# Low halves of keys and queries: from a TensorE product with a ScalarE copy to one VectorE difference

### What does this kernel compute?

```python
h = embed(x); h = concat([h, txt])            # 32 x 192 x 128
xn = layernorm(h)
Q, K, V = xn @ W_q.T, xn @ W_k.T, xn @ W_v.T  # 8 heads of 16
attn = softmax(Q @ K.T / sqrt(16))
y = (attn @ V) @ W_o.T + xn
h = h + layernorm(y) * gamma + beta
xf = layernorm(h)
gate_vals, idx = top_k(xf @ router_w, 2); gates = softmax(gate_vals)
for e in range(8):
    out += where(idx == e, gates, 0) * layernorm_e(xf + relu(xf @ w1[e] + b1[e]) @ w2[e] + b2[e])
h = h + out
```

### Which lines change?

The low halves are now one VectorE difference: `sbk` less the high halves just written, straight into the planes of the low halves. TensorE's product `take_high`, the matrix `minus` and ScalarE's second copy are gone, and what waited for that copy (the store of the planes, the next tenant of `sbk`) waits for the difference. The lists of TensorE, ScalarE, VectorE, GpSimd and SyncE and the tenants' orders for the banks are laid anew for the attention stage; the expert stage and the final sum are as they were.

```diff
-            def take_high(p):
-                pe.wait_ge(a_hi, p + 1)
-                for i in range(2):
-                    last = pe.matmul(sbk[:, i, 0:COLS], minus[:, :], kq[p % 2][:, 3 * i, :], start=False, stop=True,
-                                     skip_group_check=True)
-                last.then_inc(pe_ng, 1)
...
-            def lo(p):
-                act.wait_ge(pe_ng, p + 1)
-                act.activation(kq[p % 2][:, 1:3, :], sbk[:, :, 0:COLS], ACT.Copy).then_inc(a_lo, 1)
...
+            def lo(p):
+
+                dve.wait_ge(a_hi, p + 1)
+                after_dma(dve, kq_out, p - 2, 2)
+                dve.tensor_tensor(kq[p % 2][:, 1:3, :], sbk[:, :, 0:COLS], kq[p % 2][:, 0:4:3, :], ALU.subtract).then_inc(d_low, 1)
...
-                     "x2tr": (a_x2T,), "log": (d_topi,), "rank": (d_rank, 2), "qk": (a_lo,), "ctr": (d_cn,)}
+                     "x2tr": (a_x2T,), "log": (d_topi,), "rank": (d_rank, 2), "qk": (d_low,), "ctr": (d_cn,)}
...
-                sp.wait_ge(a_lo, p + 1)
+                sp.wait_ge(d_low, p + 1)
...
 S_ORDER = """
-    qk:0 qk:1 qk:2 qk:3 qk:4 qk:5 s0:0 s1:0 s2:0 s3:0 s4:0 s5:0 qk:6 s0:1 s1:1 s2:1 s3:1 s4:1 s5:1 s0:2 s1:2
...
+    qk:0 qk:1 qk:2 qk:3 qk:4 s0:0 s1:0 s2:0 s3:0 s4:0 s5:0 s0:1 s1:1 s2:1 qk:5 s3:1 s4:1 s5:1 s0:2 s1:2 s2:2
...
-            tokens(0); tokens(1); embed(0); tokens(2); embed(1); tokens(3); embed(2); turn_x(0); key_query(0); embed(3)
-            take_high(0); turn_x(1); value(0); tokens(4); key_query(1); value(1); tokens(5); take_high(1); embed(4)
...
+            tokens(0); tokens(1); embed(0); tokens(2); embed(1); turn_x(0); key_query(0); embed(2); value(0); tokens(3)
+            tokens(4); turn_x(1); key_query(1); embed(3); embed(4); value(1); maxima(0, 0); turn_x(2); tokens(5)
...
+            mish4(2); moments1(1); gated1(2); gated2(2); place(2); stats1(2); lo(0); moments1(2); mish1(3); mish2(3)
```

More of the change, by code:

```diff
@@ new lines @@
+    mxtr:0 w3:6 v:3 tok:7 tok:8 xtr:4 v:4 mxtr:1 w3:7 mxtr:2 w3:8 tok:9 xtr:5 tok:10 v:5 w3:9 cntr:0 mxtr:3 o:0
+    w3:10 tok:11 cntr:1 xtr:6 mxtr:4 o:1 x2tr:0 v:6 log:0 cntr:2 w3:11 o:2 rank:0 xtr:7 x2tr:1 v:7 xtr:8 log:1
+    cntr:3 mxtr:5 o:3 rank:1 x2tr:2 log:2 v:8 tok:12 mxtr:6 rank:2 x2tr:3 cntr:4 log:3 w3:12 o:4 xtr:9 rank:3
+    v:9 xtr:10 cntr:5 tok:13 mxtr:7 v:10 o:5 x2tr:4 mxtr:8 log:4 w3:13 xtr:11 rank:4 cntr:6 x2tr:5 v:11 o:6
+    log:5 mxtr:9 xtr:12 rank:5 v:12 tok:14 cntr:7 x2tr:6 mxtr:10 o:7 log:6 w3:14 rank:6 cntr:8 xtr:13 tok:15
@@ L548, in _ @@
[L548 to L557, removed]
@@ new lines, in _ @@
+            xnorm(10); x2t(0); soft(3, 0); vcopy(6); soft(3, 1); soft(3, 2); ct(2); soft(3, 3); gate_exp(0)
+            context(3, 0); soft(3, 4); payload(1); soft(3, 5); xt(7); xnorm(11); soft(4, 0); context(3, 1); hi(7)
+            x2t(1); vcopy(7); xt(8); ct(3); gate_exp(1); hi(8); payload(2); mxt(5); x2t(2); soft(4, 1); soft(4, 2)
+            soft(4, 3); context(4, 0); soft(4, 4); gate_exp(2); soft(4, 5); gexp(12); soft(5, 0); vcopy(8); payload(3)
+            soft(5, 1); mxt(6); context(4, 1); soft(5, 2); soft(5, 3); x2t(3); context(5, 0); soft(5, 4); ct(4)
@@ new lines, in _ @@
+            soft(5, 5); gate_exp(3); soft(6, 0); xt(9); context(5, 1); hi(9); vcopy(9); soft(6, 1); ct(5); xt(10)
+            xnorm(12); soft(6, 2); mxt(7); gexp(13); soft(6, 3); context(6, 0); soft(6, 4); payload(4); hi(10); x2t(4)
+            soft(6, 5); soft(7, 0); vcopy(10); soft(7, 1); mxt(8); context(6, 1); soft(7, 2); xt(11); gate_exp(4)
+            soft(7, 3); payload(5); context(7, 0); soft(7, 4); ct(6); x2t(5); xnorm(13); hi(11); soft(7, 5); soft(8, 0)
+            gate_exp(5); vcopy(11); soft(8, 1); mxt(9); xt(12); context(7, 1); soft(8, 2); gexp(14); soft(8, 3)
@@ new lines, in _ @@
+            context(8, 0); soft(8, 4); ct(7); soft(8, 5); payload(6); hi(12); vcopy(12); context(8, 1); soft(9, 0)
+            x2t(6); mxt(10); soft(9, 1); gate_exp(6); soft(9, 2); soft(9, 3); context(9, 0); soft(9, 4); ct(8); xt(13)
+            soft(9, 5); gexp(15); xnorm(14); hi(13); payload(7); vcopy(13); soft(10, 0); mxt(11); x2t(7); soft(10, 1)
+            context(9, 1); soft(10, 2); soft(10, 3); gate_exp(7); context(10, 0); soft(10, 4); ct(9); soft(10, 5)
+            xt(14); payload(8); hi(14); x2t(8); xnorm(15); vcopy(14); soft(11, 0); context(10, 1); soft(11, 1)
@@ new lines, in _ @@
+            soft(11, 2); mxt(12); soft(11, 3); gate_exp(8); context(11, 0); soft(11, 4); ct(10); xt(15); soft(11, 5)
+            payload(9); hi(15); x2t(9); context(11, 1); soft(12, 0); soft(12, 1); mxt(13); soft(12, 2); vcopy(15)
+            soft(12, 3); gate_exp(9); ct(11); context(12, 0); soft(12, 4); soft(12, 5); payload(10); soft(13, 0)
+            context(12, 1); x2t(10); soft(13, 1); soft(13, 2); gate_exp(10); soft(13, 3); context(13, 0); soft(13, 4)
+            mxt(14); ct(12); soft(13, 5); payload(11); context(13, 1); x2t(11); soft(14, 0); ct(13); soft(14, 1)
@@ L788, in _ @@
-            key_query(4); turn_max(0); maxima(1, 0); turn_x(5); tokens(6); take_high(4); maxima(1, 1); value(4)
-            tokens(7); maxima(1, 2); key_query(5); maxima(1, 3); take_high(5); maxima(1, 4); score(0, 0); embed(6)
-            maxima(1, 5); score(0, 1); maxima(2, 0); score(0, 2); score(0, 3); maxima(2, 1); weigh(0, 0); score(0, 4)
-            maxima(2, 2); score(0, 5); maxima(2, 3); weigh(0, 1); maxima(2, 4); turn_max(1); maxima(2, 5); embed(7)
-            turn_x(6); tokens(8); maxima(3, 0); turn_max(2); key_query(6); maxima(3, 1); value(5); take_high(6)
@@ L793, in _ @@
-            maxima(3, 2); score(1, 0); maxima(3, 3); score(1, 1); maxima(3, 4); embed(8); tokens(9); score(1, 2)
-            turn_context(0); score(1, 3); weigh(1, 0); maxima(3, 5); score(1, 4); maxima(4, 0); score(1, 5)
-            maxima(4, 1); score(2, 0); weigh(1, 1); maxima(4, 2); score(2, 1); maxima(4, 3); turn_max(3); embed(9)
-            turn_c(0); score(2, 2); turn_context(1); project(0); score(2, 3); maxima(4, 4); weigh(2, 0); maxima(4, 5)
-            score(2, 4); turn_c(1); tokens(10); maxima(5, 0); score(2, 5); turn_max(4); project(1); score(3, 0)
@@ L798, in _ @@
-            maxima(5, 1); weigh(2, 1); score(3, 1); maxima(5, 2); score(3, 2); turn_context(2); score(3, 3); weigh(3, 0)
-            turn_x2(0); maxima(5, 3); embed(10); score(3, 4); turn_c(2); route(0); maxima(5, 4); score(3, 5); turn_x(7)
-            project(2); maxima(5, 5); turn_x2(1); score(4, 0); weigh(3, 1); count(0); key_query(7); turn_context(3)
-            turn_max(5); route(1); take_high(7); maxima(6, 0); turn_c(3); value(6); score(4, 1); project(3)
-            maxima(6, 1); score(4, 2); count(1); tokens(11); maxima(6, 2); score(4, 3); weigh(4, 0); maxima(6, 3)
@@ L803, in _ @@
-            score(4, 4); maxima(6, 4); score(4, 5); score(5, 0); turn_x2(2); weigh(4, 1); score(5, 1); route(2)
-            turn_context(4); score(5, 2); embed(11); value(7); turn_x(8); score(5, 3); weigh(5, 0); count(2)
-            maxima(6, 5); score(5, 4); turn_x2(3); maxima(7, 0); score(5, 5); turn_max(6); route(3); maxima(7, 1)
-            key_query(8); turn_c(4); maxima(7, 2); value(8); take_high(8); turn_x(9); maxima(7, 3); count(3); project(4)
-            maxima(7, 4); key_query(9); weigh(5, 1); maxima(7, 5); take_high(9); value(9); tokens(12); score(6, 0)
@@ L808, in _ @@
-            turn_context(5); turn_max(7); turn_x(10); score(6, 1); maxima(8, 0); key_query(10); maxima(8, 1)
-            take_high(10); maxima(8, 2); embed(12); score(6, 2); turn_c(5); value(10); maxima(8, 3); score(6, 3)
-            weigh(6, 0); turn_x2(4); maxima(8, 4); project(5); score(6, 4); maxima(8, 5); score(6, 5); maxima(9, 0)
-            score(7, 0); weigh(6, 1); maxima(9, 1); score(7, 1); maxima(9, 2); turn_max(8); route(4); score(7, 2)
-            turn_x(11); turn_context(6); score(7, 3); weigh(7, 0); key_query(11); turn_x2(5); maxima(9, 3); count(4)
@@ L813, in _ @@
-            take_high(11); turn_c(6); value(11); maxima(9, 4); score(7, 4); project(6); score(7, 5); maxima(9, 5)
-            route(5); score(8, 0); weigh(7, 1); maxima(10, 0); score(8, 1); turn_context(7); score(8, 2); turn_max(9)
-            count(5); score(8, 3); weigh(8, 0); maxima(10, 1); score(8, 4); turn_c(7); tokens(13); maxima(10, 2)
-            score(8, 5); project(7); maxima(10, 3); turn_x(12); score(9, 0); weigh(8, 1); maxima(10, 4); key_query(12)
-            turn_context(8); turn_x2(6); take_high(12); maxima(10, 5); score(9, 1); embed(13); value(12); turn_max(10)
@@ L818, in _ @@
-            maxima(11, 0); score(9, 2); route(6); turn_c(8); tokens(14); maxima(11, 1); score(9, 3); weigh(9, 0)
-            maxima(11, 2); score(9, 4); project(8); maxima(11, 3); score(9, 5); count(6); maxima(11, 4); score(10, 0)
-            weigh(9, 1); score(10, 1); maxima(11, 5); score(10, 2); turn_context(9); score(10, 3); weigh(10, 0)
-            turn_max(11); turn_x2(7); embed(14); maxima(12, 0); score(10, 4); turn_x(13); route(7); turn_c(9)
```

(116 more changed lines are left out.)

195 lines of the change are left out of this document (65 added, 130 removed).

### Where does the old version spend its time?

One profiled execution on the slowest core, in us unless ns is written; L12 is line 12 of the kernel. 1 busy time (PEld: TensorE's weight loads), 2 busy tenths in 40 slices (PEclk: granted clock), 3 DMA queues, 4 the chain that ended last, 5 costly groups with the idle time before them and its releaser, 6 DMA issues.

```text
span 666.0 us, 15558 instructions
## 1 busy us (share of the span) xinstructions
PE 499.3 (75%) x4639; PEld 387.4 (58%) x4639; DVE 439.6 (66%) x1726; ACT 329.3 (49%) x729; POOL 362.9 (54%) x502
## 2 busy tenths in 40 slices
PE   2578768978778788888697412999999999999200
PEld 1455435555535455655365312999999999999200
DVE  7867666856755479776354540577777777777475
ACT  2175547656546367655355200555555555555062
POOL 5341223577723645756537752377777777777600
PEclk9999778988978789897787555999999999999755
DMA  5155754543562212333100156788888888884196
GB/s 132 48 155 159 176 123 111 117 112 98 131 155 85 89 45 56 97 93 103 34 6 30 34 199 185 260 251 278 253 274 260 265 270 260 269 261 165 27 374 172
DMA packets 78691, 103.40 MB, mean 155 GB/s; under 512 B 14526, under 2 KB 61793, under 8 KB 78610
## 3 DMA queue, kind: packets, MB, share of 16 engines
q1 hardware_dynamic: 71970, 89.49, 46.1%
q0 software_dynamic: 6640, 12.94, 5.6%
HBM read 74.06 MB, written 34.91 MB: 164 GB/s over the span
## 4 chain that ended last, share of the span: by engine, by line
PE 48%; SPq 15%; DVE 10%; issue 8%; DMA 8%; ACT 3%; POOL 3%; another core or an unknown queue 3%; POOLq 0%; DVEq 0%; ACTq 0%
PE sbk L852 8%; PE avb L862 7%; PE gen L862 7%; PE mbk L852 7%; SPq L361 5%; SPq L378 3%; DMA stack_d<-kq 3%; SPq L353 3%; DMA stk<-stack_d 3%; PE avb L721 2%; PE avb L724 2%; PE sbk L706 2%; PE gen L845 2%; PE mbk L679 2%
## 5 line engine op out<-in xcount | busy, mean ns | idle before, releaser
L973 DVE TENSOR_REDUCE mx<-mbk 128x4 f32<-128x768 f32 x96 | 91.5, 953 | 67.1 <-PE mbk L679 52.5
L1370 POOL DMA_INDIRECT expert_d<-pexs,dest x110 | 115.6, 1051 | 28.5 <-issue 27.3
L1339 POOL DMA_INDIRECT sorted_d<-pay,slot x96 | 95.9, 998 | 44.4 <-issue 24.6
L514 ACT ACTIVATE pexs<-sbk 128x768 f32<-128x768 f32 x96 | 77.6, 808 | 49.7 <-PE sbk L706 39.8
L581 ACT ACTIVATE pexs<-gen 128x256 f32<-128x256 f32 x55 | 21.1, 384 | 86.0 <-PE gen L845 84.8
L1365 POOL TENSOR_TENSOR rs<-ve,neghalf 128x2 f32<-128x2 f32 x55 | 41.3, 751 | 39.6 <-DVE ve L1229 29.0
L679 PE MATMUL mbk<-stk 48*64 48x192 f16 (+1 forms) x512 | 36.4, 270 | 31.8 <-DVE mx L973 17.6
L706 PE MATMUL sbk<-stk 49*64 49x192 f16 (+1 forms) x512 | 36.5, 271 | 22.0 <-ACT pexs L514 12.6
L1300 POOL TENSOR_TENSOR kept<-h,lnb 128x384 f32<-128x384 f32 x16 | 16.0, 1002 | 62.4 <-DVE h L948 62.4
L679 PEld LDWEIGHTS mbk<-stk 48*64 48x64 f16 (+1 forms) x512 | 13.8, 103 | 55.1 <-issue 41.0
L721 PE MATMUL avb<-pexs,vxs 128*32 128x192 f32 x512 | 41.4, 401 | 1.6 <-issue 1.6
(11 more groups left out here) (197 smaller groups left out, 1270.6 us busy)
## 6 DMA issues: line engine op xcount, KB each, us to landing
stk<-pack_d SPq DMA_DIRECT2D x37, 706.5 KB
pexs<-pack_d SPq DMA_DIRECT2D x18, 706.5 KB
stk<-stack_d SPq DMA_DIRECT2D x64, 144.0 KB, 3.2
xn<-sorted_d SPq DMA_DIRECT2D x55, 132.0 KB
stack_d<-kq SPq DMA_DIRECT2D x16, 384.0 KB
pack_d<-in_w SPq DMA_DIRECT2D x16, 256.0 KB
stack_d<-kq SPq DMA_DIRECT2D x16, 192.0 KB
sorted_d<-padrow SPq DMA_DIRECT2D x8, 330.0 KB
```

Source lines behind the costliest of these rows:

```text
L514: act.activation(pex[p % 2][m][:, :, :], sbk[:, :, 0:COLS], ACT.Exp, scale=0.25).then_inc(a_pex, 1)
L973: dve.tensor_reduce(dst, mbk[:, :, 0:COLS].rearrange("p h (c s) -> p h c s", c=2), AX.X, ALU.max).then_inc(d_mx, 1)
L1339: pool.indirect_dma_start(sorted_d[:, :], bass.IndirectOffsetOnAxis(ap=slot[p % 6][:, 2 * k + w:2 * k + w + 1], axis=0), pay[p % 6][:, k, ...
L1370: pool.indirect_dma_start(expert_d[:, :], bass.IndirectOffsetOnAxis(ap=dest[fin % 6][:, k:k + 1], axis=0), ye[fin % 4][:, k, :], None, bou ...
```

### How long did it take before?

| | before |
|---|---|
| median of 3 runs | 668.1 us (664.59 to 669.37) |
| profiled execution | 668.11 us, span 666.0 us, mean granted clock 0.872 of full speed |
| PE, PEld busy | 499.3 us (75%), 387.4 us (58%) |
| DVE, ACT, POOL busy | 439.6 us (66%), 329.3 us (49%), 362.9 us (54%) |
| of that in the last 291 us (375 to 666) | PE 213.15, DVE 171.45 + 21.81, ACT 113.68 + 14.78, POOL 173.81 + 2.59 us |
| first product of the experts on the chain that ended last | at 413.01 us |
| first product by minus the identity | at 37.3 us |

### What was expected?

Hand-over between in-order engines through one-tenant banks was taken to set the attention stage's pace, TensorE closest to its limit. Largely overlapping gains of 10.4 and 10 us, less VectorE delays, left 8 us net: 660 us, range 646 to 676.

### What happened to the run time?

Slower: a run takes 1.3% more time than it did.

| | before | after |
|---|---|---|
| median of 10 runs each, same chip | 668.7 us (659.7 to 680.75) | 675.31 us (671.18 to 678.72) |
| ratio after / before | | 1.0129, 95% interval 1.0082 to 1.0175 |
| span and mean granted clock of the profiled execution | 666.0 us, 0.872 | 674.4 us, 0.832 |
| PE / DVE / ACT busy in the span | 499.3 / 439.6 / 329.3 us | 512.1 / 448.0 / 318.2 us |

What follows compares the result with a forecast made beforehand.

Steps and rivals of the forecast that it cites:

- Removed work: Attention stage: 32 products of 326 ns, 10.4 us of TensorE, and 16 copies of 811 ns, 13.0 us of ScalarE, go.
- added work: Attention stage, VectorE: 16 differences at an estimated 0.95 to 1.05 us each, about 16 us in all.
- The score banks held for a shorter time: Attention stage: a prompt difference gives back 0.6 to 1.7 us a pair, 10 us or more over 16 pairs.
- VectorE's work would mostly fill its waits: Attention stage: most of VectorE's added 16 us fills waits, with 57 us free in 180; part delays maxima's reductions.
- The net gain of 8 us: Whole kernel: gain left after TensorE's 10.4 us and the banks' 10 us largely coincide and some VectorE work delays reductions.
- The strongest way to the other side: Attention stage: VectorE's in-order differences delay reductions freeing maxima banks, reaching TensorE; 679 us; slower by over 1% had 0.25.

### Why was the prediction wrong: the order was left out, and TensorE's time was counted at one clock?

The forecast was 660 us, 8 us faster; measured were 675.3 us, 1.3% slower than before. The time lies inside the range of 646 to 676 only by its upper end, on the other side of no change.

**Main cause.** The new order of the lists costs time by itself, and it does so in TensorE's products, which take longer. (All ratios are to the kernel before, run on the same chip.) With the new order and the old operations (TensorE's product and ScalarE's second copy put back) the kernel was slower than before by 1.0% (interval 0.5 to 1.5%); with the new operations it was slower by 1.3%. Up to the experts' first product TensorE was busy 304.7 us instead of 291.3, and idle 115.7 us instead of 119.8. Its clock was at the lower of its two levels for 142 us between 38 and 395 us, against 109 before.

By the ratios the loss has two parts of about the same size. One is the late order: with the instructions behind 306 us back in their old order, the kernel after went from a ratio of 1.0129 to 1.0068. The other is TensorE's clock: 96 products that nobody reads (dead products), put into TensorE's gaps, raised the granted clock from 0.832 to 0.875 and brought the kernel after to 0.998, a gain of 1.5%, where gaps filled by the same rule gained the kernel before 0.9% (0.9909, interval 0.9838 to 0.9979). The clock's part of the loss is the 0.6% between the two gains. Both edits at once gave 0.9918 (0.9881 to 0.9955), as much as the kernel before with dead products. That dead products gain is shown with the late order new and old (1.0129 to 0.998, and 1.0068 to 0.9918). The two parts of 0.6% are estimates, as the intervals behind each overlap; the kernel with both edits supports their sum.

**Step by step.**

- Removed work, 10.4 us of TensorE and 13.0 us of ScalarE, and added work, about 16 us on VectorE at 0.95 to 1.05 us each: right in the main. Measured were 15.1 us in 16 pieces of 941 ns. The 10.4 us are count times duration; the two products of a pair overlap, and TensorE's busy time with all of them was 8.5 us.
- The score banks held for a shorter time, 10 us or more over 16 pairs: nearly right. From the end of the high copy to the end of the low halves the sum fell by 8.5 us, from 32.3 to 23.8.
- VectorE's work would mostly fill its waits, with a part of it delaying reductions: right in kind. VectorE's wait ahead of the maxima's reductions fell from 67.1 to 52.9 us, about what was added. But TensorE's waits for banks that these reductions still read rose from 18.5 to 23.2 us, and to 24.1 us with the exchange alone in the old order, where the order alone had 16.7 (one profiled execution each): some 5 us of the added work reached TensorE.
- The net gain of 8 us: this step failed. It took time off TensorE as time off the kernel, at one clock. TensorE had gaps before, and the removed products ran in a stage that is paced by hand-overs. With these products gone, TensorE was busy 13.4 us longer up to the experts, as more of the rest ran at half the clock. The exchange alone, in the old order, also lowered the granted clock (0.851 in the mean of its runs, against 0.862) and brought no clear gain (ratio 1.005, interval 0.994 to 1.016). The clearest sign is the opposite edit: the 96 dead products made the kernel 1.5% faster.
- The new order itself had no term in the sum. It was treated as the means by which the exchange takes effect. It is a change of its own over the whole stage, and alone it cost 1.0%, or 7 us.
- The strongest way to the other side was given as VectorE's differences delaying the reductions, with 679 us. The time came out near that, but not mainly by that way: the delay is in the traces with some 5 us, yet with the order alone, without any difference on VectorE and with less waiting for the reductions than before, the kernel was already 1.0% slower. That 675.3 lies near 679 is luck.

**What stays open.** Whether the exchange by itself gains or loses a little is not settled: in the old order its ratio was 1.005 with an interval of 0.994 to 1.016, and in the new order it moved the ratio from 1.0103 to 1.0129, well inside the intervals. How the late order costs its 4 us (0.6%) beyond the clock is not traced to one wait. How much of the dead products' gain is the clock's rests on one control: with products of 8 by 8 columns at the same places the ratio was 1.0081 (1.0016 to 1.0146) against 0.998 (0.9931 to 1.0029), but the one profiled execution of each starts the experts at the same time (416.7 and 416.8 us). And the dead products help the old order too (0.9%), so the clock is a loss that both kernels have, and the new one has more of it.

### What carries over to other kernels?

Read the granted clock of the stage before pricing work off TensorE. Where the engine idles between short bursts and its clock goes up and down, a product taken away may leave the time as it is, and a product added into a gap may shorten it. A change that comes with newly laid lists is two changes: price the order apart, and measure it with the old operations in it. When comparing stretches of two orders, take marks behind which the same work is left; a mark inside a reordered list moves with the order.

### What did the runs show of the hardware that was not expected?

Dead products paid here. Filling gaps of 0.35 us and more with products into a bank that was free raised the granted clock of the runs: 0.870 to 0.890 instead of 0.824 to 0.854 in the new order, 0.887 to 0.927 instead of 0.861 to 0.877 in the old one, for 1.5% and 0.9% of the time. The same number of products as in the new order, of 8 by 8 columns at the same places, left the clock at 0.845 to 0.856 and gained 0.5%, which the interval does not tell from nothing. In the section "HAM oscillation" the page "TensorE: Matmul & The Clock Gate" of the Trainium skill tells of a kernel whose waits between bursts of products let the clock fall again and again. The traces here agree: behind the idle 3.23 us at 40 us, six products took 1.49 us instead of 0.83, and over the stage the low level held for 109 us of 357 even in the faster of the two orders.
